# Rescaling factors of an online softmax sent through the transposing DMA with the probabilities

**Profile.** One profiled execution on the slowest core, in us unless ns is written; L12 is line 12 of the kernel. 1 busy time (PEld: TensorE's weight loads), 2 busy tenths in 40 slices (PEclk: granted clock), 3 DMA queues, 4 the chain that ended last, 5 costly groups with the idle time before them and its releaser, 6 DMA issues.

```text
span 1029.6 us, 17289 instructions
## 1 busy us (share of the span) xinstructions
PE 935.0 (91%) x6152; PEld 875.5 (85%) x6152; DVE 739.8 (72%) x1449; ACT 595.6 (58%) x971; POOL 325.1 (32%) x268
## 2 busy tenths in 40 slices
PE   5999999999999999999999999999999999998000
PEld 4999999999999999999999999999999999765000
DVE  6566669776877778677787668877787777513777
ACT  3465757667767658666676766766686576510000
POOL 3463543322333332333332233333223333000201
PEclk9999999999999999999999999999999999999555
DMA  9658474543455344454444335344336555540000
GB/s 271 144 132 168 98 163 75 109 92 57 99 92 94 85 72 99 88 109 76 75 95 95 88 71 108 73 95 103 65 80 131 103 132 140 120 172 1 0 0 5
DMA packets 256788, 99.74 MB, mean 97 GB/s; under 512 B 210433, under 2 KB 248193, under 8 KB 256705
## 3 DMA queue, kind: packets, MB, share of 16 engines
q1 hardware_dynamic: 256704, 98.66, 45.4%
HBM read 47.11 MB, written 0.13 MB: 46 GB/s over the span
## 4 chain that ended last, share of the span: by engine, by line
PE 85%; DVE 8%; POOL 2%; issue 2%; ACT 1%; DMA 1%; SPq 0%; DVEq 0%; POOLq 0%; ACTq 0%
PE p_kv L454 17%; PE p_kv L455 17%; PE p_kv L456 17%; PE p_s L454 5%; PE p_o L454 4%; PE p_o L456 4%; PE p_o L455 4%; PE p_s L456 4%; PE p_s L455 4%; PE p_kv L644 3%; PE p_f L498 2%; DVE tt L1260 2%; DVE sums L1264 2%; PE p_kv L584 1%; PE p_f L522 1%
## 5 line engine op out<-in xcount | busy, mean ns | idle before, releaser
L875 POOL TENSOR_TENSOR rc<-rc,rs 128x448 f32<-128x448 f32 x112 | 131.6, 1175 | 372.2 <-DVE rs L1026 372.0
L455 PE MATMUL p_kv<-wv_lo,ct_hi 128*128 128x256 f32 x784 | 221.8, 283 | 0.0
L454 PE MATMUL p_kv<-wv_hi,ct_hi 128*128 128x256 f32 x784 | 221.8, 283 | 0.0
L456 PE MATMUL p_kv<-wv_hi,ct_lo 128*128 128x256 f32 x784 | 221.7, 283 | 0.0
L880 POOL TENSOR_TENSOR kt_lo<-rc,kt_hi 128x448 fp32r<-128x448 f32 x112 | 152.8, 1364 | 151.2 <-ACT kt_hi L708 151.2
L1042 DVE SCALAR_TENSOR_TENSOR planes<-scores,planes 128x896 f16<-128x896 f32 x112 | 124.6, 1113 | 89.0 <-ACT planes L734 88.1
L454 PE MATMUL p_kv<-ct_hi,wk_hi 128*128 128x448 f32 x448 | 165.0, 368 | 5.2 <-DVE ct_lo L995 5.2
L456 PE MATMUL p_kv<-ct_hi,wk_lo 128*128 128x448 f32 x448 | 164.4, 367 | 0.0
L455 PE MATMUL p_kv<-ct_lo,wk_hi 128*128 128x448 f32 x448 | 164.3, 367 | 0.0
L1058 DVE CUSTOM_DVE_ANT_0 scores<-p_s,mask_sb,n_run 128x896 f32<-128x896 f32 x112 | 128.7, 1149 | 46.2 <-PE p_s L456 44.9
L454 PEld LDWEIGHTS p_kv<-wv_hi,ct_hi 128*128 128x128 f32 x784 | 150.3, 192 | 0.5
(11 more groups left out here) (142 smaller groups left out, 1705.1 us busy)
## 6 DMA issues: line engine op xcount, KB each, us to landing
ctx_raw<-in_ctxT SPq DMA_DIRECT2D x49, 256.0 KB, 3.6
stage<-in_wq SPq DMA_DIRECT2D x16, 512.0 KB, 6.4
turned<-planes SPq DMA_TRANSPOSE x224, 3.0
cos_sb<-in_cosT SPq DMA_DIRECT2D x7, 448.0 KB, 3.7
sin_sb<-in_sinT SPq DMA_DIRECT2D x7, 448.0 KB, 5.3
mask_sb<-in_mask SPq DMA_DIRECT2D x14, 224.0 KB, 3.7
wo_ct<-in_wo SPq DMA_DIRECT2D x1, 2304.0 KB, 13.6
stage<-in_wk SPq DMA_DIRECT2D x4, 512.0 KB, 3.7
```

The lines of the kernel that those rows point to most:

```text
L454: nc.tensor.matmul(out, w_hi, x_hi, start=start, stop=False)
L455: nc.tensor.matmul(out, w_hi, x_lo, start=False, stop=False)
L456: return nc.tensor.matmul(out, w_lo, x_hi, start=False, stop=stop)
L875: nc.gpsimd.tensor_tensor(rc[:, i % 2, 0:HB], rc[:, i % 2, 0:HB], rs[:, i % 2, 0:HB], ALU.add).then_inc(k_rotated, 1)
```

**Starting point.**

| | before |
|---|---|
| median of 3 runs (lowest to highest) | 1031.24 us (1031.12 to 1031.69) |
| profiled execution, and its span | 1031.36 us, 1029.6 us |
| TensorE busy, whole span | 935.0 us (91%) |
| TensorE busy between 150 and 900 us | 749.30 us of 750 |
| VectorE, ScalarE, GpSimd busy | 739.8, 595.6, 325.1 us |
| mean granted clock | 0.96; 1.00 until 945 us, 0.52 behind it |
| chain that ended last | TensorE 85%, VectorE 8%, GpSimd 2% |
| spreading transposes | 112 of 271 ns |
| transposing DMAs | 224, 3.0 us each to landing |

**Computes.**

```python
x = x + xattn(layernorm(x), ctx, ctx, mask, wq, wk, wv, wo)   # q 64x512, ctx 6272x512
#   q = rope(q @ wq); k = rope(ctx @ wk); v = ctx @ wv; 4 query heads share a key head
#   softmax(q k^T / sqrt(128) + mask) v, then @ wo
x = x + gelu(layernorm(x) @ ((w1^T w2^T) * sparse_mask) + b2)
x = x + streams(layernorm(x))    # 4 streams of 128, 50 Sinkhorn rounds, a 128x128 branch
```

**Patch.** The score tile, the planes and the turned tile get an eighth tile of 128 columns. ScalarE writes each query's factor into its 128 columns of scores, and the high and low planes take them along; the transposing DMA then delivers the factor of every query in every partition. GpSimd adds the two turned factor tiles into `spread`, and VectorE multiplies acc by it from there, later in the slot than before. TensorE's transposes into p_f at the start of each slot go, with the waits beside them. To make room, small tiles of the last layers move to memory that the blocks use, and x, wbranch and wffn are loaded at the end (x for the second time).

```diff
@@ -26,6 +26,8 @@
+BF = BK + P
 NB = KEYS // BK
@@ -113,9 +115,9 @@
         R_V = region(4 * 2 * KT * 2 * DH)
-        R_S = region(4 * 2 * BK)
-        R_PLANES = region(2 * 2 * 2 * BK)
-        R_TURNED = region(2 * 2 * KT * QC)
+        R_S = region(4 * 2 * BF)
+        R_PLANES = region(2 * 2 * 2 * BF)
+        R_TURNED = region(2 * 2 * (KT + 1) * QC)
         R_PT = region(4 * 2 * KT * QC)
@@ -130,9 +132,9 @@
         v_lo = place("v_lo", [P, KT, 2 * DH], F32R, R_V + 4 * KT * 2 * DH)
-        scores = place("scores", [P, 2, BK], F32, R_S)
-        planes = place("planes", [P, 2, 2, BK], F16, R_PLANES)
-        turned = place("turned", [P, 2, 2, KT, P], F16, R_TURNED)
+        scores = place("scores", [P, 2, BF], F32, R_S)
+        planes = place("planes", [P, 2, 2, BF], F16, R_PLANES)
+        turned = place("turned", [P, 2, 2, KT + 1, P], F16, R_TURNED)
         pt_hi = place("pt_hi", [P, KT, QC], F32R, R_PT)
@@ -169,45 +171,55 @@
-        x_sb = sb("x_sb", [TOK, D])
-        fac = sb("fac", [P, 16])
+        spread = sb("spread", [P, QC])
-        wf_sb = sb("wf_sb", [P, DC, 24])
+        wf_sb = place("wf_sb", [P, DC, 24], F32, R_TURNED + 6656)
-        wb_sb = sb("wb_sb", [P, P])
+        wb_sb = place("wb_sb", [P, P], F32, R_TURNED + 6144)
...
+        x_sb = place("x_sb", [TOK, D], F32, R_S)
+        x_again = place("x_again", [TOK, D], F32, R_TURNED + 4096)
@@ -351,6 +363,7 @@
                     need(sp, read, 2 * (h - 1) + i + 1)
+                    need(sp, factor_spread, 2 * (h - 1) + i + 1)
                     sp.dma_start_transpose(turned[:, i, plane, :, :], planes[:, i, plane, :]).then_inc(done[i], 16)
@@ -377,9 +390,8 @@
                 load_stage(n)
-            for dst, src in ((hb_sb, "hbase"), (gate_sb, "gate"), (wb_sb, "wbranch")):
+            for dst, src in ((hb_sb, "hbase"), (gate_sb, "gate")):
                 sp.dma_start(dst[:, :], A[src]).then_inc(tail_loaded, 16)
-            sp.dma_start(wf_sb[:, :, :], A["wffn"].rearrange("(c p) n -> p c n", p=P)).then_inc(tail_loaded, 16)
@@ -442,7 +454,11 @@
             sp.wait_ge(pt_lo_ready, 2 * HKV * NB)
+            sp.wait_ge(factor_spread, 2 * HKV * NB)
+            sp.dma_start(x_again[:, :], A["x"]).then_inc(x_loaded, 16)
             sp.dma_start(b2_sb[:, :], A["b2"]).then_inc(b2_loaded, 16)
+            sp.dma_start(wb_sb[:, :], A["wbranch"]).then_inc(tail_loaded, 16)
+            sp.dma_start(wf_sb[:, :, :], A["wffn"].rearrange("(c p) n -> p c n", p=P)).then_inc(tail_loaded, 16)
             sp.wait_ge(pool_step, POOL_END)
@@ -515,13 +531,6 @@
-        def pe_spread(pe, h, s, g, src):
-            for i in range(2):
-                col = 2 * (2 * g + s) + i
-                last = nc.tensor.transpose(p_f[:, i * P:(i + 1) * P], src[:, col:col + 1].to_broadcast([P, P]), ident[:, :])
-            last.then_inc(factor_spread, 1)
@@ -540,7 +549,7 @@
             h = 2 * u + s
-            pg, psn = (g, 0) if s else ((g - 1) % UNITS, 1)
+            psn = 0 if s else 1
             v_count = 4 * u if s else 4 * (u - 1)
@@ -553,16 +562,9 @@
-            if prev:
-                pe.wait_ge(factor_ready, 2 * h)
-                need(pe, acc_scaled, h - 1)
-                if b == 0:
-                    pe.wait_ge(q_products, min(h + 2, HKV))
-                pe_spread(pe, h - 1, psn, pg, fac)
             pe_scores(pe, b, g, s, 0)
             fill(0)
             if b == 0 and h + 2 < HKV:
-                need(pe, acc_scaled, h)
                 pe_project_q(pe, h + 2)
@@ -648,9 +650,6 @@
             v_count = 16 * NB - 4
-            pe.wait_ge(factor_ready, 2 * h + 2)
-            pe.wait_ge(acc_scaled, h)
-            pe_spread(pe, h, 1, UNITS - 1, fac)
             inv_spread_pair(0)
@@ -715,20 +714,22 @@
                 act.wait_ge(landed[i], 16 * (h + 1))
-                nc.scalar.activation(dst[:, :, q], turned[:, i, plane, :, :], ACT.Copy, scale=1.0 / LIFT).then_inc(ready, 1)
+                nc.scalar.activation(dst[:, :, q], turned[:, i, plane, 0:KT, :], ACT.Copy, scale=1.0 / LIFT).then_inc(ready, 1)
         def act_exp(act, b, g, s, i):
             n = 2 * (2 * (UNITS * b + g) + s) + i
             col = 2 * (2 * g + s) + i
             c = slice(col, col + 1)
             act.wait_ge(scores_masked, n + 1)
-            nc.scalar.activation(fac[:, c], n_run[:, (b + 1) % 2, c], ACT.Exp, bias=n_run[:, b % 2, c], scale=-1.0
-                                 ).then_inc(factor_ready, 1)
-            nc.scalar.activation(scores[:, i, :], scores[:, i, :], ACT.Exp, bias=n_run[:, b % 2, c], scale=-1.0,
+            need(act, sums_kept, n - 1)
+            nc.scalar.activation(scores[:, i, BK:BF], n_run[:, (b + 1) % 2, c].to_broadcast([P, P]), ACT.Exp,
+                                 bias=n_run[:, b % 2, c], scale=-1.0).then_inc(factor_ready, 1)
+            nc.scalar.activation(scores[:, i, 0:BK], scores[:, i, 0:BK], ACT.Exp, bias=n_run[:, b % 2, c], scale=-1.0,
                                  accum_out=rsum[:, c]).then_inc(probs_ready, 1)
         def act_plane(act, b, g, s, i):
             h = 2 * (UNITS * b + g) + s
+            act.wait_ge(factor_ready, 2 * h + i + 1)
             act.wait_ge(probs_ready, 2 * h + i + 1)
@@ -881,6 +882,14 @@
+            def spread_factor(h, i):
+                pool.wait_ge(hi_turned[i], 16 * (h + 1))
+                pool.wait_ge(lo_turned[i], 16 * (h + 1))
+                need(pool, acc_scaled, h)
+                nc.gpsimd.tensor_tensor(spread[:, i * P:(i + 1) * P], turned[:, i, 0, KT, :], turned[:, i, 1, KT, :], ALU.add
+                                        ).then_inc(factor_spread, 1)
@@ -901,11 +910,16 @@
                     w_lo(2 * g + 2)
+                h = 2 * (UNITS * b + g)
                 if (b, g) != (0, 0):
                     rotate(b, g, 3)
+                    for i in range(2):
+                        spread_factor(h - 1, i)
                 if first:
                     rotate_q(2 * g + 2)
                     w_lo(2 * g + 3)
+                for i in range(2):
+                    spread_factor(h, i)
                 if nb == NB:
@@ -917,6 +931,8 @@
                     pool_unit(b, g)
+            for i in range(2):
+                spread_factor(8 * NB - 1, i)
             for at in (DVE_VAR2, DVE_VAR3, DVE_MS):
@@ -1055,7 +1071,7 @@
                 need(dve, planes_ready, 2 * (h - 1) + i + 1)
-                nc.vector.tensor_tensor_reduce(out=scores[:, i, :].rearrange("p (f n) -> p f n", f=2),
+                nc.vector.tensor_tensor_reduce(out=scores[:, i, 0:BK].rearrange("p (f n) -> p f n", f=2),
                                                in0=p_s[:, :, 0:HB], in1=mask_sb[:, :].rearrange("p (f n) -> p f n", f=2),
@@ -1067,13 +1083,14 @@
                     c = slice(2 * (2 * g + s) + i, 2 * (2 * g + s) + i + 1)
-                    nc.vector.scalar_tensor_tensor(out=l_run[:, c], in0=l_run[:, c], scalar=fac[:, c], in1=rsum[:, c],
+                    nc.vector.scalar_tensor_tensor(out=l_run[:, c], in0=l_run[:, c], scalar=scores[:, i, BK:BK + 1], in1=rsum[:, c],
                                                    op0=ALU.mult, op1=ALU.add).then_inc(sums_kept, 1)
             def acc_scale(h, head):
-                dve.wait_ge(factor_spread, h + 1)
+                dve.wait_ge(factor_spread, 2 * h + 2)
                 need(dve, acc_added, h)
-                nc.vector.tensor_tensor(acc[:, head, :], acc[:, head, :], p_f[:, 0:QC], ALU.mult).then_inc(acc_scaled, 1)
+                nc.vector.scalar_tensor_tensor(out=acc[:, head, :], in0=spread[:, :], scalar=1.0 / LIFT, in1=acc[:, head, :],
+                                               op0=ALU.mult, op1=ALU.mult).then_inc(acc_scaled, 1)
@@ -1127,8 +1144,6 @@
-                if prev:
-                    acc_scale(h - 1, ph)
                 mask_scores(b, g, s, 0)
@@ -1151,12 +1166,14 @@
                     if prev:
+                        acc_scale(h - 1, ph)
                         acc_add(h - 1, ph)
                     split_ctx(0, 0, 1, 2, 3)
                     fill(2)
                     split_ctx(0, 4, 5)
                 else:
                     fill(2)
+                    acc_scale(h - 1, ph)
                     acc_add(h - 1, ph)
@@ -1191,7 +1208,8 @@
                 dve.wait_ge(pe_step, PE_Y + k)
-                step(nc.vector.tensor_tensor(x1[:, half], p_kv[k][0:TOK, 0:D // 2], x_sb[:, half], ALU.add))
+                dve.wait_ge(x_loaded, 32)
+                step(nc.vector.tensor_tensor(x1[:, half], p_kv[k][0:TOK, 0:D // 2], x_again[:, half], ALU.add))
                 half_stats(x1, k, half)
```

More of the change, by code:

```diff
@@ L182, in perceiver, with late @@
         l_inv = sb("l_inv", [P, 16])
-        wf_sb = sb("wf_sb", [P, DC, 24])
+        wf_sb = place("wf_sb", [P, DC, 24], F32, R_TURNED + 6656)
         hb_sb = sb("hb_sb", [TOK, 24])
         gate_sb = sb("gate_sb", [TOK, 1])
-        wb_sb = sb("wb_sb", [P, P])
[L188 to L208, removed]
```

(29 more changed lines are left out.)

**Effect.** Change in run time: +0.84%.

The changed kernel takes 1039.97 us (median, 1039.36 to 1040.23) where the kernel before takes 1031.18 in the same rounds: 1.0084 times as long, 95% interval 1.0071 to 1.0097. The prediction was 1032 us, in a range up to 1038.

A forecast was written before the change was run, and what follows sets the result against it. TensorE was taken to bound the blocks of keys. Units 0.0 to 0.15 us longer gave 0 to 4 us over 24 units; 1 to 2 us might come back, the tail lose half a microsecond: 1032 us, range 1025 to 1038.

The forecast's parts named there:

- only the odd head's spread is on the path: TensorE's transposes at head starts: removal takes 0.23 us off at the odd head, none at the even one, already waiting for keys.
- the ordinary unit would be 0.0 to 0.15 us longer: Unit of two heads: 0.23 us off at the odd head against 0.2 to 0.38 us more chain.
- all units behave like the ordinary one: The 24 units behind the first block: each 0.0 to 0.15 us longer, together 0 to 4 us.
- VectorE's later rescaling has 2 us of slack and costs nothing: VectorE's multiplication of acc, later in the slot: about 2 us of slack, so no cost.
- the transposing DMA, GpSimd's sums and the second read of x cost nothing: DMA and added sums: about 2 us of slack, no cost; second read of x done long before use.
- the tail: The kernel's end: it may lose half a microsecond.
- the first block and the last unit give back 1 to 2 us: First block, fuller with query projections, and last unit, without that chain: may give back 1 to 2 us.

**Why the prediction was wrong.**

**The main cause.** The kernel became 8.8 us slower above all because VectorE's low plane grew from 896 to 1024 columns, 1.09 to 1.23 us, on the path that sets the units of two heads. With that instruction alone back at 896 columns (the low parts of the factors left out) and everything else of the change kept, the kernel took 1030.96 us, 0.9995 times the kernel before (0.9985 to 1.0004): an amount as large as the whole loss was gone. In an ordinary unit two low planes of the odd head lie on this path, 0.26 us; in the six units that also split the next block's context four do, 0.53 us. It was not the only cost. Moving the even head's rescaling of acc earlier saved 3.7 us by itself, and ScalarE's extra columns cost about 1.5 us more (1030.96 to 1029.25 us, in rounds that differ by half a microsecond). Against these some 14 us stood too small a gain: with the spreading transposes left out behind the first block of the kernel before, so that it rescales by old factors, and nothing moved, it took 1027.08 us in place of 1031.22. With all three costs taken away (the factors replaced by a constant) the changed kernel took 1025.65 us; that it is 1.4 us below the 1027.08 lies for the most part in the first three units, 114.29 us against 115.23, and was not followed further.

**That only the odd head's spread is on the path: right, a little too large.** The prediction took 0.23 us per unit off there, from two loads that start 0.21 us apart, and nothing at the even head, where TensorE waited already for kt_lo, the low part of the keys that GpSimd makes. Leaving the transposes out saved 0.18 us per ordinary unit, 4.1 us in all, and the listed waits of TensorE for kt_lo grew from 1.5 to 19.2 us in the changed kernel.

**That the ordinary unit would be 0.0 to 0.15 us longer: right in size by luck, wrong in its engine.** It went from 30.34 to 30.40 us. Of 0.2 to 0.38 us more on the chain the prediction put 0.25 us on ScalarE (factor and high plane, 128 columns more each) and perhaps 0.1 on VectorE; the profile names kt_hi of ScalarE as the releaser of GpSimd's kt_lo. The chain did grow by 0.26 us, but by two low planes of VectorE, 0.13 each: with VectorE's low plane narrow, ordinary units took 30.14 us whether ScalarE's instructions were wide or narrow. In all eight kernels profiled, each kt_lo that begins during a low plane ends 0.99 to 1.04 us after it, while its start lies anywhere from 0.10 to 0.91 us behind the start of that plane. The Trainium skill, "SBUF — State Buffer", section "Who interferes with whom", states that a VectorE instruction with two SBUF inputs contends with a GpSimd instruction that reads SBUF. Its section "SBUF: two separate sides", again of the Trainium skill, states that the one that starts first keeps the shared pair of ports for the whole instruction and the other is blocked. The traces agree: the low plane reads scores and the high plane, and the kt_lo behind it takes 2.00 us where the undisturbed one takes 1.15.

**That all units behave like the ordinary one: the step that failed.** The prediction multiplied 0.0 to 0.15 us by the 24 units behind the first block. But six units, the last of the first block and five of those 24, also split the next block's context, and they grew from 30.26 to 31.66 us, 1.40 each and 8.4 in all. In the kernel before, VectorE had only 0.24 us of idle time ahead of the keys' products in the one that was read in detail. The parts, as the edits took them out one after another: VectorE's columns 0.53 us, ScalarE's columns 0.30 (31.13 to 30.83; here VectorE waits for the high plane twice), the later place of the even head's rescaling 0.59 (30.83 to 30.24), the rest 0.12, less the 0.14 that the missing transposes give: 1.40. With the rescaling alone moved back it was 0.56 in place of 0.59, so the order matters little.

**That VectorE's later rescaling has 2 us of slack and costs nothing: wrong in these six.** Moved ahead of the second low plane, into time in which VectorE waits for ScalarE, it made the changed kernel 1036.29 us instead of 1039.97. The prediction gave it about 2 us of slack and did not look at these six units by themselves.

**That the transposing DMA, GpSimd's sums and the second read of x cost nothing: nearly so.** With seven tiles in the DMA (and a constant in place of the factors) the changed kernel took 1038.97 us, 1.0 less, which is within the intervals. With ScalarE and VectorE at the old widths and the rescaling earlier, again with a constant in place of the factors, and with the eight-tile DMA and GpSimd's sums in place, it took 1025.65 us, less than the kernel before without its transposes. What is left for GpSimd's sums is about 0.13 us in each of the six units: the split of the context takes 4.58 us there in the mean instead of 4.45, longer where such a sum runs beside it. That this is their doing is read from the traces, not tried. The second read of x was not tried by itself. Half a microsecond had been set for the tail; the small layers at the end became 0.5 us shorter, within what this stretch varies between kernels.

**That the first block and the last unit give back 1 to 2 us: wrong.** The first three units took 115.30 us in place of 115.20 and 0.2 us more went ahead of them; the last unit gave back 0.4 us.

**What to carry to other kernels.**

When a tile rides along with a transfer, price it on every engine that writes the wider tile and not by the engine that is relieved: here the transposes of TensorE were worth 4 us, and 128 columns more in each of VectorE's low planes cost about 9. Look at each kind of unit by itself, the one with extra work first; a mean over all units, or the timeline of an ordinary one, hides the unit whose slack is a quarter of a microsecond. And where an instruction of GpSimd takes longer than its twin, look for the VectorE instruction that runs beside it: its end, not the named releaser, may be what counts.

**What the runs showed of the hardware.**

GpSimd's subtraction of 128x448 (kt_lo), 1.15 us undisturbed, ended 0.99 to 1.04 us behind the end of VectorE's low plane whenever it had begun during one, 47 to 49 times in each of eight kernels, though it had started anywhere from 0.10 to 0.91 us after that plane's start. It works in the other direction too: VectorE's two one-column sums of the softmax, 0.34 us together in an even head, take 2.23 us in the odd head. In the odd head of the changed kernel shown above they begin at 507.34 us, while this subtraction still runs, and end at 509.57, together with the GpSimd addition behind it (508.40 to 509.56). The exp of 128 broadcast columns took 0.40 us on ScalarE where the one-column exp took 0.29, and the transposing DMA of eight tiles landed in 3.3 us where seven took 3.0.
